# Which fields the last pair fetches by hand, and who copies the last blocks: one change to a DLRM forward kernel

## The edit

By-hand pairs are eight instead of nine: pair 15 leaves. Its two odd fields are gathered by POOL with two ordinary indirect DMAs, issued ahead of the other 24 gathers of the last pair, and are transposed first. The block copies of pairs 14 and 15 are shared by DVE and ACT (before: pair 15 alone). In the tail, gram_products(15, 0) comes ahead of top(14) on PE, and its block copies ahead of out_evac(14) on DVE. ACT's stores of pairs 13 and 14 stand between its block copies.

```diff
-    BY_HAND = [2, 4, 5, 7, 9, 10, 12, 14, 15]
+    BY_HAND = [2, 4, 5, 7, 9, 10, 12, 14]
...
-    LAST_CHUNKS = [(0, 0, 4), (0, 4, LK), None, (1, 0, 4), (1, 4, 5), (1, 5, LK)]
+    LAST_CHUNKS = [None, (0, 0, 4), (0, 4, LK), (1, 0, 4), (1, 4, 5), (1, 5, LK)]
     HALF_DONE = [3, 6]
+
+    SHARED = range(LAST_PAIR - 1, NP)
...
                 if chunk is None:
+                    for u in range(2):
+                        nc.gpsimd.indirect_dma_start(
+                            emb[:, LAST_PAIR % PR, HAND_K, u, :], None, tables_v[:, :],
+                            bass.IndirectOffsetOnAxis(ap=row_idx[:, 2 * LAST_PAIR + u, HAND_K:HAND_K + 1], axis=0),
+                        ).then_inc(last_rows_in[i], 16)
                     continue
...
-                if m < LAST_PAIR:
+                if m not in SHARED:
                     gram_evac(nc.vector.tensor_copy, BLOCKS, m, half).then_inc(gram_ready, 1)
                 else:
                     gram_evac(nc.vector.tensor_copy, DVE_BLOCKS, m, half).then_inc(gram_tail_dve, 1)
...
+            gram_blocks(LAST_PAIR, 0)
             out_evac(LAST_PAIR - 1)
-            gram_blocks(LAST_PAIR, 0)
...
-            for done in range(LAST_PAIR):
+            for done in range(SHARED.start - 1):
                 if done * 7 // 3 + 7 >= len(pieces):
                     store(done)
 
-            act.wait_ge(top_in_psum[LAST_PAIR % 2], LAST_PAIR // 2)
-            for half in range(2):
-                act.wait_ge(gram_in_psum, LAST_PAIR * 2 + half + 1)
-                gram_evac(nc.scalar.copy, ACT_BLOCKS, LAST_PAIR, half).then_inc(gram_tail_act, 1)
+            for m in SHARED:
+                act.wait_ge(top_in_psum[m % 2], m // 2)
+                for half in range(2):
+                    act.wait_ge(gram_in_psum, m * 2 + half + 1)
+                    gram_evac(nc.scalar.copy, ACT_BLOCKS, m, half).then_inc(gram_tail_act, 1)
+                    if half == 0 and m == LAST_PAIR:
+                        store(m - 1)
+                if m < LAST_PAIR:
+                    store(m - 1)
             store(LAST_PAIR)
...
+            def blocks_out(count):
+                first = 2 * SHARED.start
+                wait_if_any(pe, gram_ready, min(count, first))
+                if count > first:
+                    pe.wait_ge(gram_tail_dve, count - first)
+                    pe.wait_ge(gram_tail_act, count - first)
...
-            last_transposes(0)
-            last_transposes(1)
+            for i in range(HALF_DONE[0]):
+                last_transposes(i)
+            gram_products(LAST_PAIR, 0)
             top(LAST_PAIR - 1)
-            last_transposes(2)
-            gram_products(LAST_PAIR, 0)
             last_transposes(3)
```

More of the change, by code:

```diff
@@ L582, in last_transposes @@
                 if LAST_CHUNKS[i] is None:
-                    for u in range(2):
-                        pe.wait_ge(by_hand_in[BY_HAND.index(LAST_PAIR)][u], 16 * P)
-                    rows = [by_hand[:, BY_HAND.index(LAST_PAIR), :, :]]
+                    pe.wait_ge(last_rows_in[i], 16 * 2)
+                    rows = [emb[:, LAST_PAIR % PR, HAND_K, :, :]]
                 else:
@@ L623, in transposes @@
                     last.then_inc(rowsT_in_psum[c], 1)
-            def gram_products(m, half):
[L628 to L632, removed]
+            def blocks_out(count):
[4 more added lines that the diff above has]
+                    pe.wait_ge(gram_tail_act, count - first)
+            def gram_products(m, half):
+                blocks_out(2 * m + half)
                 if m == LAST_PAIR:
@@ L650, in top @@
                 nc.tensor.matmul(mlp_ps[q][:, 0:NO], h2[:, m // 2, q * P:(q + 1) * P], wd_sb[:, :], start=True, stop=False)
[L652 to L656, removed]
+                blocks_out(2 * m + 2)
                 for t in range(NS):
```

## The computation

```
x = relu(dense @ W0 + b0); x = relu(x @ W1 + b1); dense_out = relu(x @ W2 + b2)   # 13 -> 512 -> 256 -> 64
emb = tables[f][sparse[:, f]]            for every field f: (2048, 26, 64)
gram = einsum('bid,bjd->bij', emb, emb)
interact = gram[:, i < j]                # 325 values per sample
out = concat([dense_out, interact]) @ Wt + bt    # (2048, 389) @ (389, 256)
```

## Baseline

| | |
|---|---|
| median of three runs | 544.02 us |
| profiled execution, its own time | 543.01 us |
| its span, first to last instruction | 541.2 us |
| PE busy | 303.3 us (56%) |
| DVE busy | 258.0 us (48%) |
| POOL busy | 376.6 us (70%) |
| ACT busy (copies alone) | 8.8 us (2%) |
| mean granted TensorE clock | 0.70 |
| DMA moved | 18.81 MB, mean 35 GB/s |

### Its profile

How to read it: one execution, slowest core, us unless ns; L and a number is a source line. 1 busy time by engine, 2 the same in 40 slices (tenths; PEclk the granted TensorE clock), 3 DMA queues, 4 the chain that set the end, 5 groups by cost and what they waited for, 6 DMA issues and landing times.

```text
span 541.2 us, 9582 instructions
## 1 busy us (share of the span) xinstructions
PE 303.3 (56%) x1752; PEld 240.6 (44%) x1752; DVE 258.0 (48%) x672; ACT 8.8 (2%) x21; POOL 376.6 (70%) x405
## 2 busy tenths in 40 slices
PE   2814761667766667678581733619163281824667
PEld 1514541546555556457461622417052260614555
DVE  5254533445575653836465450715536163551823
ACT  2000000000000000000000000000000000000012
POOL 5777777777777777777777777777777777777100
PEclk9965575777597957777677575856657575565889
DMA  7222224222222223232222222322222222221100
GB/s 108 29 29 31 31 47 90 38 29 38 29 29 38 28 30 38 30 37 28 38 28 35 32 37 30 38 29 30 37 29 39 28 38 28 31 36 28 20 11 11
DMA packets 25850, 18.81 MB, mean 35 GB/s; under 512 B 15575, under 2 KB 19385, under 8 KB 25772
## 3 DMA queue, kind: packets, MB, share of 16 engines
q0 software_dynamic: 12736, 13.07, 16.7%
q1 hardware_dynamic: 6612, 2.52, 5.3%
q10 hardware_dynamic: 6442, 2.61, 5.0%
HBM read 15.25 MB, written 2.10 MB: 32 GB/s over the span
## 4 chain that ended last, share of the span: by engine, by line
ACTq 52%; issue 13%; SPq 10%; DMA 9%; PE 8%; DVE 7%; DVEq 0%
ACTq L248 40%; ACTq L242 11%; SPq L248 6%; DMA by_hand<-in_L_rec_tables_dram 4%; DVE gram L232 4%; DMA w_tri<-in_L_rec_Wt_dram 3%; PE gram_ps L642 3%; PE mlp_ps L569 2%; PE mlp_ps L658 2%; SPq L242 2%; DMA w_gram<-w_tri 1%; SPq L281 1%; DVE h L413 1%; DMA raw_idx<-n_r_sparse_features_dram 1%; DVE embT L209 1%
## 5 line engine op out<-in xcount | busy, mean ns | idle before, releaser
L317 POOL DMA_INDIRECT emb<-in_L_rec_tables_dram,row_idx x374 | 353.1, 944 | 117.6 <-issue 113.9
L232 DVE COPY gram<-gram_ps 32x96 f32<-32x96 f32 x496 | 161.1, 325 | 97.0 <-PE gram_ps L642 85.6
L621 PE MATMUL rowsT_ps<-ident,emb 128*128 128x128 f32 x187 | 37.1, 333 | 134.8 <-DMA emb<-in_L_rec_tables_dram,row_idx 127.5
L642 PE MATMUL gram_ps<-embT 64*128 64x100 f32 x1024 | 91.3, 345 | 27.5 <-DVE gram L232 14.4
L642 PEld LDWEIGHTS gram_ps<-embT 64*128 64x128 f32 x1024 | 85.3, 254 | 37.0 <-issue 37.0
L621 PEld LDWEIGHTS rowsT_ps<-ident,emb 128*128 128x128 f32 x187 | 24.6, 166 | 146.4 <-issue 145.7
L209 DVE COPY embT<-rowsT_ps 128x512 f32<-128x512 f32 (+1 forms) x60 | 47.7, 851 | 85.5 <-PE rowsT_ps L621 85.1
L658 PE MATMUL mlp_ps<-w_gram,gram 128*128 128x256 f32 x224 | 70.1, 481 | 4.4 <-DVE gram L232 4.3
L569 PE MATMUL mlp_ps<-h,w_sb 128*128 128x256 f32 x128 | 48.7, 561 | 32.6 <-DVE h L413 32.6
L658 PEld LDWEIGHTS mlp_ps<-w_gram,gram 128*128 128x128 f32 x224 | 57.5, 258 | 17.8 <-DVE gram L232 5.2
L569 PEld LDWEIGHTS mlp_ps<-h,w_sb 128*128 128x128 f32 x128 | 37.1, 297 | 45.4 <-DVE h L413 37.0
(11 more groups left out here) (39 smaller groups left out, 45.4 us busy)
## 6 DMA issues: line engine op xcount, KB each, us to landing
by_hand<-in_L_rec_tables_dram SPq DMA_DIRECT2D x1152, 0.2 KB
by_hand<-in_L_rec_tables_dram ACTq DMA_DIRECT2D x1152, 0.2 KB
emb<-in_L_rec_tables_dram,row_idx POOLq DMA_INDIRECT x374, 4.8
out_dram<-out_sb ACTq DMA_DIRECT2D x16, 128.0 KB, 14.1
w_gram<-w_tri SPq DMA_DIRECT2D x3, 192.0 KB
w_sb<-in_L_rec_W_dram SPq DMA_DIRECT2D x1, 512.0 KB
emb<-in_L_rec_tables_dram,last_idx POOLq DMA_INDIRECT x24, 3.5
raw_idx<-n_r_sparse_features_dram SPq DMA_DIRECT2D x2, 182.0 KB, 4.2
```

Of the source, the lines that this page charges most:

```text
L232: last = copy(by_quad[FP * g:FP * (g + 1), t0:NS, :, half * HG:(half + 1) * HG, s], gram_ps[FP * s:FP * (s + 1), :, :, src:src + SQ * (NS ...
L317: nc.gpsimd.indirect_dma_start(emb[:, m % PR, k, u, :], None, tables_v[:, :], bass.IndirectOffsetOnAxis(ap=row_idx[:, 2 * m + u, k:k + 1], ...
L621: last = nc.tensor.transpose(rowsT_ps[c % 2][:, k - ks.start, :, :], rows.rearrange("p u e -> p (u e)"), ident[:, :])
L642: last = nc.tensor.matmul(gram_ps[:, u, a, 0:SQ * (F - 1)], samples.rearrange("p s f -> p (s f)"), samples[:, :, 1:F], start=True, stop=True)
```

## Measured

Run time went down by 3.1%.

The changed kernel takes 527.94 us (median of four runs, 523.91 to 528.19) against 543.89 of the kernel before (543.68 to 544.22): ratio 0.9687, 95% interval 0.9648 to 0.9727, 16 us faster. The forecast was 527.3. Run again beside the experiments it took 527.67 (five runs, 526.14 to 528.33; ratio 0.9702, 0.9679 to 0.9724).

A forecast was written before the change was run, and what follows sets the result against it. Bound: a backlog of one DMA engine, not ACT's issuing. PE and DVE steps reach 508.3, plus 16.2 gives span 524.5; with 1.8 around it 526.3, and 1.0 for the median, 527.3 us; range 522 to 534.

The forecast's parts named there:

- The lag and its draining: DMA backlog once by-hand rows end at 444: 20 us, shrinking 0.82 or 0.43 us per us, gone before POOL is done.
- the low end: Least cost of one POOL gather to the slow DMA engine: 0.23 us, backlog gone at 468.
- the middle value: Middle cost of one POOL gather to the slow DMA engine: 0.45 us, backlog gone at 475.
- the high end: Highest cost of one POOL gather to the slow DMA engine: 0.71 us, backlog gone at 490.
- The floor: POOL's last gather starts at 503.96, lands 3.4 later at 507.4; with 12.1 behind it the span is at least 519.5.
- half 1's transposes start: Last pair on PE: after gram(15, 0) ends at 503.0, top(14) takes 5.25 ahead of these transposes, giving 508.3.
- from there to the end: Tail from half 1's transposes to the span's end: same work as from 524.99 in the kernel before, 16.2 us.
- The spare matmuls (4, 3 and 5) stay on that path, as now: Spare matmuls in the PE tail, counted on the path in both kernels, inside the unchanged 16.2 us.
- POOL's own backlog: Rival: late gathers are their own ring's, last one lands at 523.7; 538.6 us in the median, chance 0.10.
- the slower case: Rival: as POOL's own backlog, but gather lag grows beyond 25 us at the last gather; at 27, 546; chance 0.03.
- Data floor: Rival: PE is through by 503 and waits for the last two chunks; 522.3 us in the median, chance 0.14.
- Half clock throughout: Rival: PE's gram products and tops all run at the slow clock; 533.3 us in the median, chance 0.13.

The follow-up runs named there:

- act_rows_only: Kernel before, pair 15 still, but SP fetches by-hand rows only for pairs 2 and 15 (output incomplete): 519.82 us, ratio 0.9563.
- one_by_hand: Changed kernel with pair 2 alone fetched, seven pairs' odd fields moved to POOL (14 gathers more): 537.93 us.
- again: The changed kernel run once more with no edit: 527.67 us; its profiled execution 527.02, span 525.2.
- old_order_few_spares: old_order with the spare matmuls cut from 4, 3, 5 to 0, 0, 5: 527.21 us.
- old_order: Changed kernel with the tail order of before, top(14) ahead of the third chunk's transposes and gram(15, 0): 524.11 us, ratio 0.9639.
- order_by_hand: Kernel before, pair 15 and block copies as there, only the tail in the new order: 549.88 us, ratio 1.0126.
- shared_three: old_order with pair 13's block copies shared with ACT as well (pairs 13 to 15): 520.98 us, ratio 0.9582.

## Looking back

### Why the prediction was right

**The bound.** One overfull DMA engine, not ACT's issuing. Shown: act_rows_only keeps ACT's list and is 24 us faster; one_by_hand adds gathers and removes their lateness. That it is one engine of the 16 the prediction had from the earlier trace rows (7.5% of 16 engines busy while three queues were late). The store at 444.63 shows it better: by the estimate above, 15 of its 16 shares come at once and the last one some 19 us later. One thing stays open: in the kernel before, the DMA share is 0.02 in 518:519, 0.04 in 519:520 and 0.00 in 520:521, yet the landings stand at 521, so the engine is not seen busy in that last stretch.

**The lag and its draining.** I took 20 us of lag at 444 and had it gone between 468 and 490. Pair 13's last gather still took 20.57; pair 14's rows were no longer waited for at 481.09, and gathers issued in 480 to 490 landed in 2.5. The queues narrow it down. The last packets of rows and of the late store are seen before 466, and the store issued at 472.76 and the gathers issued beside it (472:475) land in 1.8 and 2.9 us. So the backlog was gone by 473: the low end (0.23 us per gather, 468) fits, the middle value (475) is a little late, and the high end (0.71, 490) is out. The end did not depend on it, since DVE is busy with pair 13 until 480.

**The floor.** Last gather at 503.96 forecast, 503.73 measured; landing 507.4 forecast, 506.2 measured (2.5 late, not 3.4).

**PE and DVE, step by step** (forecast; the quick execution; `again`):

| step | forecast | after | again |
|---|---|---|---|
| gram(14, 0) starts | 484.0 | 483.55 | 483.45 |
| second gram of pair 14 ends | 494.95 | 492.9 | 494.9 |
| gram(15, 0) ends | 503.0 | 501.4 | 503.5 |
| half 1's transposes start | 508.3 | 506.38 | 509.47 |
| from there to the end | 16.2 | 15.7 | 15.7 |
| span | 524.5 | 522.1 | 525.2 |

The tail took 0.5 less than forecast; gram(15, 0) and top(14) together took 1.6 more in `again`. The block copies were sized at 0.5 and 2.7 us of gain for pair 14's halves; the runs show 1.7 (new order) to 3.3 (old order) for both together. Top(14) was sized at 5.25 and took 6.2 in `again`, 5.2 in the quick one. That these come out so close owes something to luck with the clock, whose levels moved one kernel's runs by 4 us; the range allowed for it.

**What was off.** "The spare matmuls (4, 3 and 5) stay on that path, as now" is wrong for the kernel before: the chain names them, but there DVE's block copies of half 0 (2.7, then 1.0 for a chunk) covered the first seven, as old_order_few_spares shows for that order (4.14 us without, 4.11 with); in the changed kernel these copies run beside top(14), and the spares (2.00 and 1.46) fill the same time in their place. The sum came out the same by that exchange. And I priced the parts together and never against each other: I did not see that the new order alone is a loss of 2 to 6 us, which old_order and order_by_hand show.

**The rivals.** POOL's own backlog, and with it the slower case: refuted by one_by_hand and act_rows_only. The Trainium skill ("DMA: Bandwidth & Descriptors", "Queues, rings and completion order") has an engine take its queues in turn by packets. As I applied it, gathers would not queue behind rows. But with 896 of the 2304 rows left out (act_rows_only) the longest landing of a gather goes from 21.0 to 7.3 us, so here they do wait for the rows; in what order the engine took them is not shown. Data floor: not reached in the changed kernel (the last transpose at 510.29, landing at 506.2), nearly so in shared_three. Half clock throughout: not seen in a profile of the changed kernel.

### What to carry to other kernels

When a chain ends in a DMA that takes ten times its usual time, compare its landing with that of other queues and look at the share of the DMA engines: little more than 1/16 of their time can be one full engine, and then the issuing engine that the chain names is not the bound. Taking load off such an engine is worth up to its backlog, and every copy or order that was cover until then turns into path: price each part of a change again behind the one that removes the wait. Fill waits with work whose result is needed, and keep cheap spare matmuls where a wait remains.

### What the runs showed of the hardware

- Single-row DMAs of 256 bytes on SP's and ACT's queues held up the gathers on POOL's queue: with 896 of the 2304 rows left out (act_rows_only), the longest landing of a gather fell from 21.0 to 7.3 us and the median from 3.5 to 2.7.
- A row is about two packets (SP's queue of the kernel before, 400 to 440: 194 packets, 101 rows issued), a gather of 128 rows about 31 (1026 packets, 33 gathers).
- A store of 128 KB is 144 packets; when it was issued into the backlog, about 135 came at once and nine some 19 us later.
- ACT copies 32 x 96 blocks out of PSUM as fast as DVE: 8 in 2.73 us on ACT and 2.71 on DVE, at the same time (501.5, the kernel after).
- Two executions of one kernel differed by 3.1 us of span, all of it in stretches with another granted clock; the runs of that kernel lay between 523.9 and 528.3.
- In old_order, leaving out seven spare matmuls that DVE's copies had covered left PE idle for 3.4 us and cost 3.1 us, through a lower granted clock in what followed.
